# One side job a round, and earlier projections and maxima, in a fused attention with 16 heads of 8

### What does this kernel compute?

```python
q = (x @ Wq + bq)            # x: layer-normed tokens, 256 x 128, as 16 heads of 8
k = (ctx @ Wk + bk)          # ctx: 1601 x 64
v = (ctx @ Wv + bv)
a = softmax(q @ k.T / sqrt(8), axis=-1)          # per head, 256 x 1601
y = x + concat_heads(a @ v) @ Wo + bo            # layer 0: + causal attention over x itself
```

### What was edited?

The maxima go 12 steps ahead of the scores instead of 6. A batch's norm, then its key and query projections, are planned 24 and 10 steps before the start of the batch before it. A round takes at most one side job (`free` looks for the next free round for both kinds of place). Jobs placed `first` (key and value projections from the context) come after both score steps of the round, in front of its second products, instead of after the first score step. The emptying of the bank moves with them. The other part of the diff only reorders branches in TensorE's program.

```diff
-SPACE8 = 6
+SPACE8, AHEAD8 = 12, 10
...
-    def first(n, kind, b, **k):
-        e = put(n, "first", kind, b, **k)
-        evac(n, "first", e)
-
-    def last(n, kind, b, **k):
+    def free(n):
         n += n % 2
         while n in taken:
             n += 2
-        taken[n] = kind
+        taken.add(n)
+        return n
+
+    def first(n, kind, b, **k):
+        n = free(n)
+        e = put(n, "first", kind, b, **k)
+        evac(n, "first", e)
+        return n
+
+    def last(n, kind, b, **k):
+        n = free(n)
         e = put(n, "last", kind, b, **k)
         evac(n + 2, "late", e)
         return n
...
-        ahead, base = (b - 1) * end, b * end
+        base = b * end
+        before = base - end
+        ahead = before - AHEAD8
+        put(ahead - 14, "rest", "ln_stats", b)
+        put(ahead - 14, "rest", "ln_rstd", b)
+        put(ahead - 12, "rest", "ln_apply", b)
+        last(ahead - 10, "x_turned", b)
+        n = ahead - 2
         for c in range(len(cross.chunks)):
-            first(ahead + 2 * c, "k_cross", b, c=c)
-            put(ahead + 2 * c, "rest", "split", b, j=c)
-        put(ahead, "rest", "ln_stats", b)
-        put(ahead, "rest", "ln_rstd", b)
-        put(ahead + 2, "rest", "ln_apply", b)
-        n = last(ahead + 4, "x_turned", b)
+            n = first(n + 2, "k_cross", b, c=c)
+            put(n, "rest", "split", b, j=c)
         n = last(n + 2, "q", b)
         if own:
             n = last(n + 2, "k_own", b)
+            last(n + 2, "v_own", b)
...
+        n = before + 8
         for j in range((cross.T + 3) // 4):
-            first(ahead + 10 + 2 * j, "v_cross", b, j=j)
-        if own:
-            last(ahead + 18, "v_own", b)
+            n = first(n + 2, "v_cross", b, j=j)
...
-            n = last(max(n + 2, done - done % 2 + 2 * (done % 2 == 0)), "quad_out", b, quad=quad)
-        put(base + end, "rest", "x_res", b)
+            n = last(max(n + 2, done + 2 - done % 2), "quad_out", b, quad=quad)
+        put(base + 20, "rest", "x_res", b)
...
-            if half == 0:
+            if half == 1:
                 plan += at.get((n0, "first"), [])
```

More of the change, by code:

```diff
@@ L224, in plan8 @@
     total = BATCH * end
-    at, units_at, taken = {}, {}, {}
+    at, units_at = {}, {}
+    taken = set()
     def put(n, place, kind, b, **k):
@@ L253, in plan8 @@
         windows[0] = (cross, 0, base - SPACE8 - cross.T, base - SPACE8)
-        free = base + cross.T * (QUADS - 1) - SPACE8
+        at_own = base + cross.T * (QUADS - 1) - SPACE8
         for s in own:
             for g in range(QUADS):
-                windows.append((s, g, free, free + s.T))
-                free += s.T
+                windows.append((s, g, at_own, at_own + s.T))
+                at_own += s.T
         for s, g, start, stop in windows:
@@ L299, in plan8 @@
     plan, gone = [], 0
-    for n0 in range(-end, max(n for n, _ in at) + 2, 2):
+    for n0 in range(-end - 24, max(n for n, _ in at) + 2, 2):
         core = 0 <= n0 < total
@@ L668, in program_pe @@
                         pe.wait_ge(S["side_done"], e.n)
[L669 to L672, removed]
                     if e.kind == "k_cross":
@@ L682, in program_pe @@
                                             start=True, stop=True)
[L683 to L686, removed]
                     if e.kind == "q":
@@ L695, in program_pe @@
                                             start=True, stop=True)
+                    if e.kind == "turn":
+                        pe.wait_ge(S["max_rows"], e.q + 1)
+                        for qt in range(QT):
+                            ins = pe.transpose(side_bank[0:4, qt * P:(qt + 1) * P], A.negmax[:, e.q % 2, qt, :], A.ident[:, :])
+                    if e.kind == "x_turned":
+                        pe.wait_ge(S["ln_done"], made + 1)
+                        for t in range(QT):
+                            ins = pe.transpose(side_bank[:, t * P:(t + 1) * P], xn[:, t, :], A.ident[:, :])
                     if e.kind == "quad_out":
```

### What did one profiled run look like?

One profiled execution on the slowest core, in us unless ns is written; L12 is line 12 of the kernel. 1 busy time (PEld: TensorE's weight loads), 2 busy tenths in 40 slices (PEclk: granted clock), 3 DMA queues, 4 the chain that ended last, 5 costly groups with the idle time before them and its releaser, 6 DMA issues. The chain is left out here.

```text
span 8696.8 us, 186575 instructions
## 1 busy us (share of the span) xinstructions
PE 7125.4 (82%) x73814; PEld 3409.2 (39%) x73814; DVE 5948.3 (68%) x12885; ACT 4900.1 (56%) x9846; POOL 2321.7 (27%) x2368
## 2 busy tenths in 40 slices
PE   6777778777878788778868999999997777887879
PEld 2333333334333333334443444444444333333335
DVE  6777777755777767667766777777764577677655
ACT  4666666652666666634535666666652366666652
POOL 1111222211111111014444555555552011111100
PEclk9989899887989888887888999999997688898889
DMA  4333333212332233110010000000002323322310
GB/s 89 76 76 76 76 73 74 65 30 53 76 76 61 64 76 74 33 31 16 15 48 11 8 9 7 9 9 9 3 4 58 75 61 82 70 61 61 75 34 13
DMA packets 319831, 417.83 MB, mean 48 GB/s; under 512 B 56533, under 2 KB 238053, under 8 KB 318968
## 3 DMA queue, kind: packets, MB, share of 16 engines
q1 hardware_dynamic: 317432, 405.36, 20.7%
q10 hardware_dynamic: 1536, 0.53, 0.0%
HBM read 225.41 MB, written 174.66 MB: 46 GB/s over the span
## 5 line engine op out<-in xcount | busy, mean ns | idle before, releaser
L724 ACT ACTIVATE a_probs<-scores_ps 128x512 f32<-128x512 f32 (+2 forms) x5248 | 2757.7, 596 | 1203.3 <-PE scores_ps L644 1160.0
L784 DVE TENSOR_REDUCE a_unit_max<-bank 128x1 f32<-128x512 f32 x3072 | 2021.7, 685 | 650.9 <-PE bank L626 611.2
L644 PE MATMUL scores_ps<-a_stack 64*128 64x256 bf16 (+1 forms) x10496 | 1787.2, 289 | 469.8 <-DMA a_stack<-a_negmax_row 223.1
L662 PE MATMUL bank<-a_probs,a_v_sb 128*9 128x256 f32 (+1 forms) x20992 | 1521.9, 412 | 0.2 <-ACT a_out_sb L731 0.2
L784 DVE TENSOR_REDUCE a_unit_max<-scores_ps 128x1 f32<-128x512 f32 x1536 | 1051.6, 685 | 388.0 <-PE scores_ps L626 372.9
L626 PE MATMUL bank<-a_stack 63*128 63x512 bf16 (+2 forms) x3413 | 1271.9, 400 | 37.0 <-DVE a_unit_max L781 14.8
L1340 ACT ACTIVATE cross_probs<-scores_ps 128x512 f32<-128x512 f32 (+1 forms) x1792 | 868.7, 571 | 590.5 <-PE scores_ps L1235 590.5
L644 PEld LDWEIGHTS scores_ps<-a_stack 64*128 64x128 bf16 (+1 forms) x10496 | 655.0, 100 | 1341.4 <-ACT a_probs L724 831.2
L1422 DVE TENSOR_REDUCE cross_unit_max<-bank 128x1 f32<-128x512 f32 x1536 | 979.2, 685 | 253.4 <-PE bank L1221 250.2
L1506 POOL TENSOR_TENSOR cross_added<-cross_probs 128x1024 f32<-128x1024 f32 x384 | 905.4, 2358 | 327.3 <-PE bank L1268 241.4
L545 POOL CAST a_parts<-a_qk 128x512 bf16<-128x512 f32 (+3 forms) x225 | 117.6, 523 | 2940.1 <-ACT a_qk L744 1854.2
(11 more groups left out here) (421 smaller groups left out, 10122.7 us busy)
## 6 DMA issues: line engine op xcount, KB each, us to landing
a_stack_dram<-a_parts SPq DMA_DIRECT2D x288, 400.2 KB, 4.2
a_stack<-a_stack_dram SPq DMA_DIRECT2D x256, 348.2 KB, 8.0
a_stack<-a_stack_dram SPq DMA_DIRECT2D x128, 444.2 KB, 15.0
a_ctxT<-in_ctxT SPq DMA_DIRECT2D x48, 400.2 KB, 4.9
a_stack_dram<-a_parts SPq DMA_DIRECT2D x288, 64.0 KB, 2.0
a_stack_dram<-a_parts SPq DMA_DIRECT2D x96, 128.0 KB, 2.2
f_x<-x_after_dram SPq DMA_DIRECT2D x32, 256.0 KB, 3.4
x_after_dram<-a_res SPq DMA_DIRECT2D x48, 128.0 KB, 1.8
```

What stands on the lines that cost most here:

```text
L644: ins = pe.matmul(score_bank[(2 * e.i + a) % 3][0:n, j * TOK + q0:(j + 1) * TOK], stack[b][rows(a, 64), 2 * e.g + j, k0:k0 + n], stack[b][ ...
L662: ins = pe.matmul(out_bank[32 * h:32 * h + V8, q0:TOK], v[0:n, e.t, 4 * e.g + h, :], A.probs[0:n, held, o + q0:o + TOK], start=(e.t == 0), ...
L724: act.activation(by_pair(A.probs[0:n, b, a * 512:(a + 1) * 512])[:, :, q0:TOK], by_pair(score_bank[(2 * e.i + a) % 3][0:n, :])[:, :, q0:TO ...
L784: ins = dve.tensor_reduce(unit_max[:, e.g % 2, qt, 2 * a + j, c:c + 1], bank[:, 0:e.s.chunks[c][1]], AX.X, ALU.max)
```

### How long did it take before?

| what | before |
|---|---|
| time, median of 3 | 8684.37 us |
| profiled execution: its time, its span | 8698.49 us, 8696.8 us |
| busy share of the span: TensorE, VectorE, ScalarE, GpSimd | 82%, 68%, 56%, 27% |
| 2400 to 3600 us (layer 1's attention), busy: TensorE, VectorE, ScalarE | 967.7, 861.7, 772.2 us |
| 2400 to 3600 us, granted TensorE clock in six stretches of 200 us | 0.87, 0.90, 0.90, 0.86, 0.85, 0.92 |
| 1200 to 1400 us: TensorE matmuls, clock | 1807, 0.95 |
| 7400 to 7600 us: TensorE matmuls, clock | 1637, 0.84 |

### Faster or slower?

Faster: a run takes 7.5% less time than it did.

The changed kernel takes 8025.3 us (median of 4 runs, 8008.72 to 8059.19). Its ratio to the kernel before is 0.925, with a 95% interval of 0.9207 to 0.9294: 7.5% faster, some 659 us.

What follows compares the result with a forecast made beforehand. The prediction took TensorE, with its long waits and the slow clock behind them, to pace the three attentions; half of near 200 us per 1200 us returns, 8% of roughly 4,900 us, so 8684 less 400 is about 8280 us, range 8070 to 8500.

Steps and rivals of the forecast that it cites:

- TensorE sets the pace: Three attentions with heads of 8: TensorE feeds ScalarE and VectorE, which mostly wait; it stands still about 20% of 2400-3600 us.
- a long wait costs more than itself: After a TensorE wait of 3.34 us, sixteen second products take 1.90 instead of 1.05 us; an estimated 4.5 us lost.
- the forecast's 2.2: Between 2400 and 3600 us: 25 waits cost 93.9 us and about 110 us of slow clock, near 200 us.
- The filling of each stage: Start of each attention stage: filling grows by six steps of maxima, some 8 us.
- Not all of the 200 us returns: Between 2400 and 3600 us: VectorE, 72% busy, would reach 87%, so about 100 us in 1200 us returns.
- The discount: Counting only half the near 200 us lost in 1200 us, because VectorE already paces some rounds.
- the two longest rows: TensorE's waits, 2400-3600 us: row of maxima, 53.8 us in 13; key projection for side bank, 40.1 us in 12.
- One side job a round, placed after both score steps, gives VectorE most of a round to empty the bank: Rounds of the attention stages: this placement was to remove the key projection's side-bank waits, 40.1 us in 1200 us.
- some 10 us more lead covers the waits for rows of maxima: Maxima 12 steps ahead instead of 6 cover row waits of at most 5.9 us, 8.6 us in the first attention.
- The strongest way to the other side: First attention: late projections push the stack's transfer behind earlier maxima, some 15 us more a batch; about 8750 us; slower 0.08.
- 8% of its 1778 us: The forecast gain rate, about 100 us in 1200 us, applied to roughly 4,900 us in the three attention stages: 400 us.

### Why was the prediction right in its direction and wrong in its size?

The prediction was 8280 us, with a range of 8070 to 8500 us and faster at 0.87. The kernel takes 8025 us.

**The main cause.** In layers 1 and 3 TensorE no longer has a long wait, so that it stays at full clock: the granted clock went from 0.89 to 1.00 and its busy share from 80.6% to 89.6%. These two stages shrank from 3008 to 2432 us, which is 576 us of the 659 us. In layer 1, 155 us of the gain are less idle time of TensorE and 127 us the same matmuls at a higher clock. Four parts add to it: a norm that does not stand in front of the bank's emptying, maxima 12 steps ahead, projections early enough that the stack is there for them, and one side job a round. With each part put on top of the one before, layers 1 and 3 measured:

| kernel | layers 1 and 3, us | whole kernel, ratio to before |
|---|---|---|
| before | 3008 | 1 |
| norm 14 steps earlier | 2859 | 0.9816 |
| and maxima 12 steps ahead | 2773 | 0.9836 |
| and projections 10 steps earlier | 2584 | 0.9529 |
| and one side job a round, with the change's other placements | 2427 | 0.9288 |
| and context projections in front of the second products: the change | 2432 | 0.925 |

What a part is worth depends on what else is there. The maxima 12 steps ahead gave these layers 86 us in this order, 106 us as the only change, and 288 us as the last part, on top of all others.

**That TensorE sets the pace and a long wait costs more than itself** was right. With the maxima alone put back to 6 steps in the changed kernel, 202 us of row waits came back in layers 1 and 3 and cost 288 us, at a clock of 0.95. That is 1.43 us for one, against the forecast's 2.2 (near 200 us for 94 us of waits). With only the norm moved 14 steps earlier, the long bank waits shrank by 67 us and these layers by 149 us, 2.2 us for one, with VectorE's faster norm in it. So the price was about right or somewhat too high; it was not too low. After one such wait of 4.92 us in the kernel before, the next 5 us ran at a granted clock of 0.51. The Trainium skill, page "TensorE: Matmul & The Clock Gate", section "HAM oscillation — how this bites in real kernels", describes a kernel whose waits for a DMA throttle the clock again for each tile of work; this trace shows the same kind of loss.

The filling of each stage, forecast at some 8 us, came out near that in the sum: the time outside the three stages grew by 25 us.

**The step that failed: "Not all of the 200 us returns. VectorE is 72% busy in this stretch and would reach 87%; it already paces some rounds. I count half, about 100 us in 1200 us".** VectorE did reach 86.4%, and this took little away: the waits of the scores for its maxima grew from 91 to 124 us in layers 1 and 3 together, 0.3 or 0.4 us at the longest. At 10.57 matmuls a microsecond instead of 8.56, the work of those 1200 us takes 971 us, so 229 us returned. The discount was not read from any row: before the change VectorE had stood idle for 650.9 and 388.0 us in front of its two groups of maxima, nearly all of it waiting for TensorE.

**A second term was left out: the short waits for the side bank.** Only the two longest rows were added up. The rows below them (at most 0.6 to 1.4 us each) were left out. In layers 1 and 3 these add up to 176 us before, and all waits for the side bank to 13 us after the change. In a kernel with all the leads but two jobs a round they were 189 us, and these layers took 2584 us; with one job a round and the tokens turned earlier they were 93 us, and the layers took 2427 us. That is 157 us that no term of the sum had.

**"One side job a round, placed after both score steps, gives VectorE most of a round to empty the bank"** named the wrong cause for the long bank wait. With the norm alone 14 steps earlier, and still two jobs in a round, the 28 waits fell from 3.4 to 0.9 us each and the kernel took 8503.8 us. The norm stood in front of the emptying in VectorE's order and waited 1.02 us for GpSimd, and two of its operations took 1.96 us beside GpSimd's splits; moved away from them, each took 334 to 346 ns. Moving the emptying helps as well: with only the maxima 12 steps ahead, which puts a turn in front of the finished quad, the same waits fell to 0.9 us too. Which of these moves does it in the changed kernel was not tried. The Trainium skill, page "SBUF — State Buffer", section "Who interferes with whom", says that VectorE and GpSimd share a pair of ports, which one instruction can hold to its end, and that `tensor_scalar` is among the operations that can claim it when their operands allow; the durations agree, though no run here tells this apart from another reason for the slowing.

**That some 10 us more lead covers the waits for rows of maxima** was true of these waits and not of the time. With the maxima alone 12 steps ahead, all 223 us of row waits went, and the kernel took 8618.6 us, only 0.6% less: 180.5 us of waits for the stack stood in their place, against 49.1 us before. The strongest way to the other side had named a stack too late for the earlier maxima, and expected it in layer 0. There it did not come: with the maxima alone layer 0 waited 17.3 us for the stack, at its start. It came in layers 1 and 3, 133.6 us in 28 waits. In the change the projections, 10 steps earlier, take it away, and waits for the stack are left only at the three starts (37.4 us in 3). That layer 0 can lose by the earlier maxima was right: with them alone it became 57 us longer, by other waits than that of the stack.

**Layer 0 was forecast too well.** 8% of its 1778 us would be 142 us; it gave 88 us. The row waits of 105.3 us are gone, but a turn now waits for the turn before it, which ScalarE can't take from the bank while an earlier row is still on its way through the DMA (35.8 us). Second products wait for exponentials (41.7 us) that stand behind such a turn in ScalarE's order, and for GpSimd's masking of others (32.0 us). Its clock is 0.94, not 1.00. With the maxima back at 6 steps in the changed kernel, layer 0 took 1679 us against 1690 us, so the longer lead brings nothing there.

What paces layers 1 and 3 now was not tried. The waits that are left are the scores' for maxima and exponentials, some 0.3 us each. Nor is all of the clock explained: with the norm moved on top of the earlier maxima, layer 1 became some 69 us shorter at a clock of 0.94 instead of 0.89, while TensorE's waits there added up to 247 us in place of 245 us.

### What carries over to other kernels?

A lead that is lengthened asks for every input earlier by as much: follow the chain of producers back to the start before counting the gain, since a wait can move up one link (with the maxima alone moved, 223 us of waits for rows went, 131 us of waits for the stack came, and the kernel gained 44 us). Price waits of TensorE of some microseconds above their length (here 1.4 to 2.2 times), add up the short ones beside the long, and don't discount the sum for an engine that the trace shows waiting. Where an engine is late to empty a buffer, look at what stands in front of the emptying in its own order; moving that away can be worth more than reordering the consumer.

### What did the runs show of the hardware that was not expected?

A transfer of 2 KB issued on ScalarE's queue took about 9 us to land (2871.39 to 2880.39 us) while eight transfers of the stack, issued by SyncE, were under way, with the DMA engines' share near 1 in 2870 to 2875 us.

```profile
2870.00:2875.00 5.00, 4.30 (x53) 1.77 (x56) 4.55 (x9) 3.88 (x9) 0.00 (x0) 1.00 1.07 177
```

Some 300 waits of at most 0.6 us in 1000 us left the granted clock at 1.00 in layer 1 after the change. With waits of up to 1.4 us and none longer it was 0.97 there in the kernel with all the leads and two jobs a round (172 us of waits in layer 1), and 0.99 with one job a round and the context projections behind the first score step (126 us of waits). In the kernels with waits of 3 us and more it was 0.95 or less.
